# Three 16-head attentions inside an eight-block kernel: each stage of a tile set one tile further behind its scores

## The chip, the cores and the metric

The kernel runs on one core of a Trainium2 chip. The metric is the device time of one execution in microseconds (us). The engines are named as the profile names them: PE multiplies matrices, PEld is its weight load, DVE is the vector engine, ACT the scalar engine, POOL the GpSimd engine, SP the queue that starts transfers. Each runs its own list of instructions in order and waits on semaphores that the others raise.

## The reference

The input `x` has 16 batches of 64 tokens with 128 features. Eight residual blocks follow one another, four pairs of an attention and a feed-forward:

```python
x = x + _L0_xattn_ref(_layernorm(x), ctx, ctx)            # 16 heads of 8, causal
x = x + _L0_ffn_ref(...)
x = x + _L1_xattn_ref(_layernorm(x), ctx, ctx, Wq, ...)   # 16 heads of 8, projections, rotary
x = x + _L1_ffn_ref(...)
x = x + _L2_xattn_ref(_layernorm(x), ctx, ctx)            # one head of 128
x = x + _L2_ffn_ref(...)
x = x + _L3_xattn_ref(ctx, _layernorm(x), mask, ...)      # 16 heads of 8, projections, mask
x = x + _L3_ffn_ref(...)
```

The three attentions with 16 heads (in what follows attention 0, 1 and 3) compute softmax(q k / sqrt(8)) v for each head and each batch, with 64 queries and 64 keys. Everything is float32.

## The kernel before

The 1024 tokens are 8 tiles of 128 (two batches each). One function per engine, each called `attention`, walks over the tiles t with the stages of a tile set apart in time. What one tile goes through:

- POOL, `keys` (line 623): spreads the keys of tile t over the heads into one of two buffers `KX`, once the scores of tile t-2 are there.
- PE, scores `s{i}.{t}`: a mask multiplied in (L1522, attentions 0 and 3 only), then q by k (L1527), into a PSUM slot of two banks.
- DVE: the maximum of each row (L1021) and the subtraction (L1022) into `PB`, one of three buffers. The subtraction frees the PSUM slot.
- ACT: the exponential in place (L772).
- PE, `p{i}.{t}`: the probabilities turned by eight transposes (L1539) into a PSUM slot. ACT copies them out into `PT` in two halves (L780), which frees the slot.
- PE: the values, `PT` by `VX` (L1552), into one half of the accumulator bank. ACT copies the result out (L787, `OT`).
- PE: the outputs turned (L1562). DVE divides by the sum of the row (L1030, L1031, and in attention 0 L1035, which adds to `X`).

In round t, PE issues the scores of tile t, the turned probabilities of t-1, the values of t-2, the turned outputs of t-3. ACT issues in its round t the exponential of t, the copies of the probabilities of t-1, the copy of the values of t-2. DVE does tile t's maximum and subtraction and the division of tile t-3. The values of tile u wait, besides their `PT`, until DVE has divided tile u-2 (`at_out`), whose half of the accumulator they take.

Extra work is threaded in at fixed rounds. In attention 0, DVE does the statistics and scaling of the first four tiles for the next blocks. In attentions 1 and 3, ACT rounds weights into `big_r` (`upper`, L759, from round 3 on, before the round's other work). What is left of them DVE forms in attention 1 (L1006) and POOL in attention 3 (L726, in turns with the keys of tiles 4 to 7). PE turns the first four tiles' output to columns (L1574, round 7) and projects it (L1581, round 8), after which the second half follows (L1574, L1581).

PSUM has three slots that all producers take in turn, in an order that `psum_plan` (line 101) writes out: a job takes the slot of the job three places ahead of it in that list and waits until that one is read. With the order before, s.t, p.(t-1), s.(t+1), ..., a tile of probabilities takes the slot of the scores of the same tile, and scores t take that of the probabilities t-3.

Of the kernel before, what the change touches and what calls it, by code (L numbers as in the profile page):

```python
# [33 lines left out]
T = 8  # L34
# [68 lines left out]
def psum_plan():  # L103
# [9 lines left out]
    def attention(i):  # L113
        for t in range(T + 1):
            if t < T:
                job(f"s{i}.{t}", 2, 1)
            if t >= 1:
                job(f"p{i}.{t - 1}")
            if i != 0 and t == 7:
                job(f"ot{i}.0", 1, 1)  # L120
            if i != 0 and t == 8:
                job(f"out{i}.0", 1, 1)
# [128 lines left out]
def build(nc, io):  # L251
# [4 lines left out]
    with ExitStack() as ctx:  # L256
# [475 lines left out]
        def _(act):  # L732
# [28 lines left out]
            def attention(i, upper_parts=()):  # L761

                for t in range(T + 2):
                    if t == 3 and upper_parts:
                        act.wait_ge(ld_l1 if i == 1 else ld_l3, 16)
                    if upper_parts and 3 <= t < 3 + len(upper_parts):
                        upper(*upper_parts[t - 3])
                    if t < T:  # L770
                        wait_read(act, f"s{i}.{t}")
                        act.activation(PB[:, t % 3, :], PB[:, t % 3, :], ACT.Exp, scale=8.0 ** -0.5)\  # L772
                            .then_inc(at_exp, 1)
                    if 1 <= t <= T:
                        u = t - 1
                        if u >= 2:
                            act.wait_ge(ot_full, 8 * ATT[i] + u - 1)
                        for p in range(2):
                            wait_full(act, f"p{i}.{u}", p + 1)
                            act.activation(half(PT[u % 2], p), half(slot(f"p{i}.{u}"), p), ACT.Copy)\  # L780
                                .then_inc(read(f"p{i}.{u}"), 1)
                    if t >= 2:
                        u = t - 2
                        act.wait_ge(ot_full, 8 * ATT[i] + u + 1)
                        if u >= 2:
                            act.wait_ge(acc_full, ACC_COUNT[f"att{i}"] + u - 1)
                        act.activation(OT[u % 2], OT_acc[u % 2], ACT.Copy).then_inc(ot_read, 1)  # L787
                    if i != 0 and t == 7:
                        out_columns(i, 0)
# [159 lines left out]
        def _(dve):  # L949
# [58 lines left out]
            def attention(i, after, lower_parts=()):  # L1008
# [4 lines left out]
                for t in range(T + 3):  # L1013
# [10 lines left out]
                    if t >= 3:  # L1024
                        u = t - 3
# [59 lines left out]
            def attention_and_norm(i, biased, l, lower_parts, lower_columns):  # L1085
# [6 lines left out]
                attention(i, {10: first}, lower_parts)  # L1092
# [41 lines left out]
            def second_norm(p):  # L1134
# [4 lines left out]
            attention(0, {6: lambda: stats_of(1, X, 0), 7: lambda: second_norm(0),  # L1139
                          8: lambda: scale(2, XN[1], 0)})  # L1140
# [321 lines left out]
        def _(pe):  # L1462
# [50 lines left out]
            def attention(i, q, wait_q, mask, v):  # L1513
                for t in range(T + 3):
# [17 lines left out]
                    if 1 <= t <= T:  # L1532
                        u = t - 1
# [8 lines left out]
                    if 2 <= t < T + 2:  # L1542
                        u = t - 2
# [13 lines left out]
                    if t >= 3:  # L1557
                        u = t - 3
                        pe.wait_ge(ot_read, 8 * ATT[i] + u + 1)
                        for g in range(2):  # L1560
                            c = slice(128 * g, 128 * g + 128)
                            ins = pe.transpose(OR_acc[u % 2][:, c], OT[u % 2][:, c], ident)  # L1562
                        ins.then_inc(acc_full, 1)
                    if i != 0 and t == 7:
                        turned_outputs(i, 0)
                    if i != 0 and t == 8:
                        project_outputs(i, 0)
# [470 lines left out]
```

## Time and profile before

| | us |
|---|---|
| median of three runs | 722.45 (721.44 to 723.61) |
| the profiled execution, its own time | 721.96 |
| its span, first to last instruction | 720.1 |
| attention 0, first mask to the turn of the next block (L1522 to L1473) | 23.26 to 62.45 |
| attention 1, first scores to the second half's turned output (L1527 to L1574) | 103.72 to 141.70 |
| attention 3, the same from its first mask | 579.77 to 618.08 |

The three attentions hold 39.2, 38.0 and 38.3 us of the 720.1. In each of them every engine has some idle time, and the next block starts when the last tile's output is there. An idle time in the rows below stands in brackets with what ended it.

### The profile page before, as it was taken

What the parts mean: (1) busy time and instruction counts of PE and PEld (TensorE: products, weight loads), DVE (VectorE), ACT (ScalarE), POOL (GpSimd) and SP (SyncE); (2) the same over time, 40 slices, a digit from 0 to 9 for tenths busy, and PEclk for the clock granted to TensorE, in tenths of its full rate; (3) what the DMA queues carried; (4) which work ended last, traced back from release to release, by engine and by line L of the source; (5) the groups of instructions that cost most, each with busy time, mean ns of one, the idle gap of its engine ahead of it and who ended that gap; (6) DMA issues with size and microseconds to landing.
All of it is one profiled execution on the core that took longest, in us unless ns stands there. A gap on an engine that the chain in (4) does not pass through costs nothing. (4 is left out here: it accounts for less than half of the span.)

```text
span 720.1 us, 12767 instructions
## 1 busy us (share of the span) xinstructions
PE 596.9 (83%) x5205; PEld 475.4 (66%) x5205; DVE 493.5 (69%) x821; ACT 225.5 (31%) x409; POOL 317.9 (44%) x286
## 2 busy tenths in 40 slices
PE   3696777778945988979999999999897388688996
PEld 1255744566844576868898888888894334466886
DVE  3787387766466748668797977888662747576665
ACT  0265416542203442121221304040203047354440
POOL 6332134100014369659796969687506248100000
PEclk9899998969987899989999999999999789889998
DMA  9900060000000106958595959587712000008301
GB/s 274 307 2 2 1 230 1 2 1 1 1 0 0 21 11 156 246 119 210 130 249 108 257 115 238 122 208 167 185 65 113 0 1 1 1 4 310 128 32 29
DMA packets 25993, 72.89 MB, mean 101 GB/s; under 512 B 5632, under 2 KB 11504, under 8 KB 25328
## 3 DMA queue, kind: packets, MB, share of 16 engines
q1 hardware_dynamic: 23248, 65.24, 34.7%
q10 hardware_dynamic: 2688, 6.84, 3.1%
q8 instruction: 41, 0.67, 0.4%
q14 instruction: 16, 0.13, 0.1%
HBM read 66.76 MB, written 1.11 MB: 94 GB/s over the span
## 5 line engine op out<-in xcount | busy, mean ns | idle before, releaser
L1609 PEld LDWEIGHTS psum<-stage,big 128*128 128x128 f32 x1280 | 153.7, 193 | 8.4 <-DVE big L1452 2.2
L1609 PE MATMUL psum<-stage,big 128*128 128x128 f32 x1280 | 156.2, 277 | 3.2 <-DVE big L1452 1.8
L609 POOL TENSOR_TENSOR rstd<-vareps,minus_half 128x4 f32<-128x4 f32 x22 | 22.8, 1038 | 186.9 <-DVE vareps L967 186.9
L682 POOL TENSOR_TENSOR big<-big 128x512 f32<-128x512 f32 x43 | 55.1, 1282 | 9.5 <-DVE big L1311 9.4
L1311 DVE TENSOR_TENSOR big<-psum,big 128x1024 f32<-128x1024 f32 x43 | 52.4, 1220 | 7.4 <-PE psum L1486 4.0
L1484 PE MATMUL psum<-KX_r,ctxR_sb_r 128*128 128x512 f32 x128 | 55.3, 432 | 0.0
L1486 PE MATMUL psum<-KX_r,PT_r 128*128 128x512 f32 x128 | 50.8, 397 | 0.0
L1485 PE MATMUL psum<-stage_r,PT_r 128*128 128x512 f32 x128 | 50.5, 395 | 0.0
L833 ACT ACTIVATE KX_r<-stage 128x1280 fp32r<-128x1280 f32 x8 | 10.2, 1270 | 127.8 <-DMA stage<-in_w_l 127.8
L1539 PEld LDWEIGHTS psum<-consts_sb,PB 128*128 128x128 f32 x192 | 23.1, 153 | 39.5 <-ACT PB L772 34.5
L1021 DVE TENSOR_REDUCE mx<-psum 128x16 f32<-128x1024 f32 x24 | 29.3, 1222 | 24.0 <-PE psum L1527 23.9
L1473 PE MATMUL psum<-consts_sb,XN 128*128 128x128 f32 x72 | 15.8, 359 | 35.7 <-DVE XN L973 31.1
L1539 PE MATMUL psum<-consts_sb,PB 128*128 128x128 f32 x192 | 29.3, 301 | 19.1 <-ACT PB L772 19.0
L1484 PE MATMUL psum<-PT_r,stage_r 128*128 128x512 f32 x100 | 44.7, 447 | 0.0
L877 ACT ACTIVATE PB<-PB,rsum 128x64 f32<-128x64 f32 x128 | 31.5, 334 | 34.0 <-DVE rsum L1303 34.0
L623 POOL TENSOR_TENSOR KX<-KT,headcol 128x1024 f32<-128x1024 f32 x16 | 31.5, 1981 | 21.9 <-PE psum L1527 21.9
L772 ACT ACTIVATE PB<-PB 128x1024 f32<-128x1024 f32 x24 | 25.4, 1057 | 49.4 <-DVE PB L1022 49.4
L1473 PEld LDWEIGHTS psum<-consts_sb,XN 128*128 128x128 f32 x72 | 10.4, 180 | 39.7 <-issue 34.6
L676 POOL TENSOR_TENSOR QT<-QT,stage 128x1024 f32<-128x1024 f32 x8 | 18.9, 2366 | 34.7 <-DMA stage<-XT 32.3
L1324 DVE TENSOR_TENSOR big<-psum,VX 128x1024 f32<-128x1024 f32 x16 | 19.6, 1224 | 20.5 <-PE psum L1609 20.5
L683 POOL TENSOR_TENSOR big<-big 128x256 f32<-128x256 f32 x43 | 31.4, 730 | 3.4
L751 ACT ACTIVATE XT<-psum 128x512 f32<-128x512 f32 x14 | 8.3, 596 | 78.3 <-PE psum L1473 78.3
(265 smaller groups left out, 1383.0 us busy)
## 6 DMA issues: line engine op xcount, KB each, us to landing
stage<-in_w_l SPq DMA_DIRECT2D x16, 512.0 KB, 7.3
gate_ring<-kept_outputs SPq DMA_DIRECT2D x32, 256.0 KB, 8.5
VX<-kept_outputs SPq DMA_DIRECT2D x32, 256.0 KB, 4.6
stage<-in_w_l ACTq DMA_DIRECT2D x1, 4224.0 KB, 30.8
OC<-kept_outputs SPq DMA_DIRECT2D x16, 256.0 KB, 10.0
XT<-kept_outputs SPq DMA_DIRECT2D x16, 256.0 KB, 8.8
small<-kept_outputs SPq DMA_DIRECT2D x16, 256.0 KB, 8.1
PB<-kept_outputs SPq DMA_DIRECT2D x16, 256.0 KB, 6.3
```

What stands on the lines that cost most here:

```text
L623: pool.tensor_tensor(KX8[t % 2], over(src, HP, 2), over(over(headcol[:, :], S, 2), 2, 1), ALU.mult)\
L682: settle(pool.tensor_tensor(yb[:, :, 0:4, :], yb[:, :, 0:4, :], yb[:, :, 4:8, :], ALU.add))
L683: settle(pool.tensor_tensor(yb[:, :, 0:2, :], yb[:, :, 0:2, :], yb[:, :, 2:4, :], ALU.add))
L877: ins = act.activation(pb, pb, ACT.Copy, scale=rsum2[:, hp % 2, g:g + 1])
L1021: settle(dve.tensor_reduce(m, sc, AX.X, ALU.max))
L1311: dve.tensor_tensor(YG[n % 3].rearrange("p (g v) -> p g v", v=64), slot(name).rearrange("p (g v) -> p g v", v=64), over(GV[:, t, 16 * hp:1 ...
L1473: ins = pe.transpose(s[:, 128 * t:128 * t + 128], XN[LN_ROWS[l]][:, 4 * p + t, :], ident)
L1484: pe.matmul(out, w[1], x[0], start=True, stop=True, skip_group_check=True)
L1485: pe.matmul(out, w[0], x[1], start=False, stop=True, skip_group_check=True)
L1486: return pe.matmul(out, w[0], x[0], start=False, stop=True, skip_group_check=True)
L1539: ins = pe.transpose(s[:, c], PB[:, u % 3, c], ident)
L1609: ins = pe.matmul(ACC[:, 128 * t:128 * t + 128], x[:, 128 * t:128 * t + 128], w, start=first and t % 4 == 0, stop=True, skip_group_check=True)
```

## The change

The probabilities are turned two tiles behind the scores where it was one, the values come three tiles behind where it was two, the outputs and their division four where it was three. The three engines' loops and `psum_plan` are moved alike, so that the rounds of the extra DVE and PE work go up by one. In ACT's round the copies now stand ahead of the exponential. ACT's `upper` keeps its rounds 3 to 6. POOL's list is not touched. No instruction is added or taken out.

```diff
     def attention(i):
-        for t in range(T + 1):
+        for t in range(T + 2):
             if t < T:
                 job(f"s{i}.{t}", 2, 1)
-            if t >= 1:
-                job(f"p{i}.{t - 1}")
+            if t >= 2:
+                job(f"p{i}.{t - 2}")
...
-                    if t < T:
-                        wait_read(act, f"s{i}.{t}")
-                        act.activation(PB[:, t % 3, :], PB[:, t % 3, :], ACT.Exp, scale=8.0 ** -0.5)\
-                            .then_inc(at_exp, 1)
-                    if 1 <= t <= T:
-                        u = t - 1
+                    if 2 <= t < T + 2:
+                        u = t - 2
                         if u >= 2:
                             act.wait_ge(ot_full, 8 * ATT[i] + u - 1)
                         for p in range(2):
                             wait_full(act, f"p{i}.{u}", p + 1)
                             act.activation(half(PT[u % 2], p), half(slot(f"p{i}.{u}"), p), ACT.Copy)\
                                 .then_inc(read(f"p{i}.{u}"), 1)
-                    if t >= 2:
-                        u = t - 2
+                    if t >= 3:
+                        u = t - 3
...
                         act.activation(OT[u % 2], OT_acc[u % 2], ACT.Copy).then_inc(ot_read, 1)
-                    if i != 0 and t == 7:
+                    if t < T:
+                        wait_read(act, f"s{i}.{t}")
+                        act.activation(PB[:, t % 3, :], PB[:, t % 3, :], ACT.Exp, scale=8.0 ** -0.5)\
+                            .then_inc(at_exp, 1)
+                    if i != 0 and t == 8:
                         out_columns(i, 0)
...
-                    if t >= 3:
-                        u = t - 3
+                    if t >= 4:
+                        u = t - 4
                         dve.wait_ge(acc_full, ACC_COUNT[f"att{i}"] + u + 1)
...
-            attention(0, {6: lambda: stats_of(1, X, 0), 7: lambda: second_norm(0),
-                          8: lambda: scale(2, XN[1], 0)})
+            attention(0, {7: lambda: stats_of(1, X, 0), 8: lambda: second_norm(0),
+                          9: lambda: scale(2, XN[1], 0)})
...
-                    if 1 <= t <= T:
-                        u = t - 1
+                    if 2 <= t < T + 2:
+                        u = t - 2
                         name = f"p{i}.{u}"
...
-                    if 2 <= t < T + 2:
-                        u = t - 2
+                    if 3 <= t < T + 3:
+                        u = t - 3
...
-                    if t >= 3:
-                        u = t - 3
+                    if t >= 4:
+                        u = t - 4
                         pe.wait_ge(ot_read, 8 * ATT[i] + u + 1)
...
-                    if i != 0 and t == 7:
+                    if i != 0 and t == 8:
                         turned_outputs(i, 0)
```

Where it moves instructions: PE at the start of attention 0. KX0 and KX1 are the key buffers of even and odd tiles, so the rows with KX are the scores of tiles 0, 1, 2. Before:

```order
L1522 MATMUL psum<-bmask_sb 128x512 x2
L1527 MATMUL psum<-KX0,XT0 64x512 x4
L1522 MATMUL psum<-bmask_sb 128x512 x2
L1527 MATMUL psum<-KX1,XT0 64x512 x4
L1539 MATMUL psum<-consts_sb,PB 128x128 x8
L1522 MATMUL psum<-bmask_sb 128x512 x2
L1527 MATMUL psum<-KX0,XT0 64x512 x4
L1539 MATMUL psum<-consts_sb,PB 128x128 x8
L1552 MATMUL psum<-PT0,VX0 18x64 x16
```

The same place in the change:

```order
L1522 MATMUL psum<-bmask_sb 128x512 x2
L1527 MATMUL psum<-KX0,XT0 64x512 x4
L1522 MATMUL psum<-bmask_sb 128x512 x2
L1527 MATMUL psum<-KX1,XT0 64x512 x4
L1522 MATMUL psum<-bmask_sb 128x512 x2
L1527 MATMUL psum<-KX0,XT0 64x512 x4
L1539 MATMUL psum<-consts_sb,PB 128x128 x8
L1522 MATMUL psum<-bmask_sb 128x512 x2
L1527 MATMUL psum<-KX1,XT0 64x512 x4
L1539 MATMUL psum<-consts_sb,PB 128x128 x8
L1552 MATMUL psum<-PT0,VX0 18x64 x16
```

The scores of tile 2 stand ahead of the first turned probabilities (L1539) now, and those of tile 3 ahead of the second.

ACT at the start of attention 3 (the rows `PB<-PB` are exponentials, the first row the two of tiles 0 and 1; `big0_r<-stage0` is `upper`). Before:

```order
L772 ACTIVATE PB<-PB 128x1024 x2
L780 ACTIVATE PT0<-psum 128x512 x2
L772 ACTIVATE PB<-PB 128x1024
L780 ACTIVATE PT1<-psum 128x512 x2
L787 ACTIVATE small<-psum 128x256
L759 ACTIVATE big0_r<-stage0 128x1024
```

The same place in the change, where the exponential is line 786, the copies are lines 776 and 783:

```order
L786 ACTIVATE PB<-PB 128x1024 x2
L776 ACTIVATE PT0<-psum 128x512 x2
L786 ACTIVATE PB<-PB 128x1024
L759 ACTIVATE big0_r<-stage0 128x1024
L776 ACTIVATE PT1<-psum 128x512 x2
L783 ACTIVATE small<-psum 128x256
```

The first `upper` follows the exponential of tile 2 directly, ahead of the copies of tile 1's probabilities and of tile 0's values.

In the new order of PSUM jobs, s.0, s.1, s.2, p.0, s.3, p.1, ..., the probabilities of tile u take (from u = 1 to u = 5) the slot of the scores of tile u+1, and scores t take (from t = 4 on) that of the probabilities of t-4.

## Rows read from the trace of the kernel before

**Rows 1.** Stretches by time: length, busy us of PE, PEld, DVE, ACT, POOL, granted clock, DMA.

```profile
38.00:54.00 16.00, 15.40 (x250) 8.91 (x248) 14.21 (x30) 10.20 (x19) 5.58 (x4) 1.00 0.00 2
...
57.00:60.00 3.00, 3.00 (x42) 2.34 (x42) 2.06 (x12) 2.50 (x6) 0.75 (x1) 0.54 0.02 5
...
117.00:136.00 19.00, 15.27 (x254) 8.90 (x246) 17.10 (x23) 14.13 (x23) 6.52 (x3) 1.00 0.01 2
136.00:143.00 7.00, 5.02 (x91) 3.76 (x90) 3.32 (x12) 4.40 (x10) 0.00 (x0) 1.00 0.00 0
...
592.00:611.00 19.00, 16.61 (x259) 9.14 (x252) 13.34 (x18) 14.81 (x24) 14.92 (x7) 1.00 0.00 1
```

**Rows 2.** Groups of 20 to 80: xcount, busy us, mean ns, idle before by releaser.

```profile
L1021 DVE TENSOR_REDUCE mx<-psum 128x16 f32<-128x1024 f32 x8 | 9.8, 1223 | 6.0 <-PE psum L1527 5.9
...
L772 ACT ACTIVATE PB<-PB 128x1024 f32<-128x1024 f32 x8 | 8.5, 1057 | 18.8 <-DVE PB L1022 18.8
...
L1031 DVE TENSOR_TENSOR ON<-psum,rsum 128x128 f32<-128x128 f32 x8 | 2.3, 292 | 0.3
...
L1030 DVE RECIPROCAL rsum<-psum 128x16 f32<-128x16 f32 x8 | 2.0, 251 | 1.2 <-PE psum L1562 1.1
```

**Rows 3.** Timeline of attention 0: start, us, engine, work [idle before <-releaser].

```profile
29.91 1.96 PE L1539 MATMUL psum<-consts_sb,PB 128*128 128x128 f32 x8 [1.98 <-ACT PB L772]
...
41.22 1.09 PE L1539 MATMUL psum<-consts_sb,PB 128*128 128x128 f32 x8
...
43.61 1.09 PE L1527 MATMUL psum<-KX,XT 64*64 64x512 f32 x8
...
29.93 1.22 DVE L1022 TENSOR_TENSOR PB<-psum,mx 128x1024 f32<-128x1024 f32 x1
34.17 1.22 DVE L1021 TENSOR_REDUCE mx<-psum 128x16 f32<-128x1024 f32 x1 [3.02 <-PE psum L1527]
...
26.33 3.76 POOL L623 TENSOR_TENSOR KX<-ctxT_sb,headcol 128x1024 f32<-128x1024 f32 x2 [7.09 <-PE psum L1527]
```

**Rows 4.** Timeline of attention 1: PE, DVE and POOL.

```profile
110.93 1.97 PE L1539 MATMUL psum<-consts_sb,PB 128*128 128x128 f32 x8 [5.26 <-ACT PB L772]
112.83 1.99 PE L1527 MATMUL psum<-KX,QT 64*64 64x512 f32 x8
...
134.63 0.64 PE L1552 MATMUL psum<-PT,VX 128*18 128x64 f32 x32
...
135.48 0.60 PE L1574 MATMUL psum<-consts_sb,ON 128*128 128x128 f32 x4
136.49 1.09 PE L1539 MATMUL psum<-consts_sb,PB 128*128 128x128 f32 x8 [0.41 <-ACT PB L772]
...
110.95 1.23 DVE L1022 TENSOR_TENSOR PB<-psum,mx 128x1024 f32<-128x1024 f32 x1
114.91 1.23 DVE L1021 TENSOR_REDUCE mx<-psum 128x16 f32<-128x1024 f32 x1 [2.73 <-PE psum L1527]
...
124.57 1.35 DVE L1006 TENSOR_TENSOR stage_r<-stage,big_r 128x1152 fp32r<-128x1152 f32 x1
...
134.12 1.22 DVE L1022 TENSOR_TENSOR PB<-psum,mx 128x1024 f32<-128x1024 f32 x1
...
104.95 4.21 POOL L623 TENSOR_TENSOR KX<-KT,headcol 128x1024 f32<-128x1024 f32 x2 [4.54 <-PE psum L1527]
```

**Rows 5.** Timeline of attention 3: DVE, ACT and POOL.

```profile
585.22 1.22 DVE L1022 TENSOR_TENSOR PB<-psum,mx 128x1024 f32<-128x1024 f32 x1
...
610.50 1.22 DVE L1022 TENSOR_TENSOR PB<-psum,mx 128x1024 f32<-128x1024 f32 x1
...
593.70 1.07 ACT L759 ACTIVATE big_r<-stage 128x1024 fp32r<-128x1024 f32 x1
...
594.84 2.36 POOL L726 TENSOR_TENSOR stage_r<-stage,big_r 128x1024 fp32r<-128x1024 f32 x1 [3.89 <-ACT big_r L759]
...
605.52 1.91 POOL L623 TENSOR_TENSOR KX<-KT,headcol 128x1024 f32<-128x1024 f32 x1
```

More of the change, by code:

```diff
@@ L113, in attention @@
     def attention(i):
-        for t in range(T + 1):
+        for t in range(T + 2):
             if t < T:
                 job(f"s{i}.{t}", 2, 1)
-            if t >= 1:
-                job(f"p{i}.{t - 1}")
-            if i != 0 and t == 7:
+            if t >= 2:
+                job(f"p{i}.{t - 2}")
+            if i != 0 and t == 8:
                 job(f"ot{i}.0", 1, 1)
-            if i != 0 and t == 8:
+            if i != 0 and t == 9:
                 job(f"out{i}.0", 1, 1)
@@ L761, in attention @@
             def attention(i, upper_parts=()):
-                for t in range(T + 2):
+                for t in range(T + 3):
                     if t == 3 and upper_parts:
@@ L1008, in attention @@
             def attention(i, after, lower_parts=()):
-                for t in range(T + 3):
+                for t in range(T + 4):
                     if t < T:
@@ L1090, in first @@
                     stats_of(l, X, 0)
-                attention(i, {10: first}, lower_parts)
+                attention(i, {11: first}, lower_parts)
                 scale(l, X, 0)
@@ L1513, in attention @@
             def attention(i, q, wait_q, mask, v):
-                for t in range(T + 3):
+                for t in range(T + 4):
                     if t < T:
@@ L1563, in attention @@
                         ins.then_inc(acc_full, 1)
-                    if i != 0 and t == 7:
+                    if i != 0 and t == 8:
                         turned_outputs(i, 0)
-                    if i != 0 and t == 8:
+                    if i != 0 and t == 9:
                         project_outputs(i, 0)
```

## The prediction

> **What bounds the kernel now.** First the stretches by time [rows 1], since what holds the kernel differs by stage. In the dense middle of attention 0 (38 to 54) PE is busy for 15.40 of 16 us and DVE for 14.21: a better order can give little there. In the middle of attention 1 (117 to 136) DVE leads with 17.10 of 19 us. In attention 3 (592 to 611) PE has 16.61, POOL 14.92, DVE 13.34 of 19. Then the groups [rows 2]: DVE's maxima of attention 0 wait 5.9 us for PE's scores, and its last divisions 1.1 us for PE's outputs. Then the timelines, which show where these waits lie. In attention 0 it is 3.02 us ahead of tile 2, because PE first waits 1.98 us for the first exponential in order to turn tile 0, and the scores of tile 2 stand behind that [rows 3]. Attention 1 has the same with 2.73 us on DVE and 5.26 us on PE [rows 4]. In attention 3 POOL waits 3.89 us for ACT's first `upper` and then has a list without a gap [rows 5]. So the gaps lie at the starts, and the middles are nearly full.
>
> **What the change removes, adds and moves.** The count of instructions stays, so every term is idle time. PE's turned probabilities no longer wait for the exponential of the tile just scored. In place of that wait, by the slot order, the probabilities of tile u wait until DVE has subtracted tile u+1. That comes one exponential (1.06 us [rows 2]) ahead of the event that held the same place, so the new wait is the milder. Queued behind it on PE are the values of u-1, the outputs of u-2 and the scores of u+3, and for those DVE waits.
>
> *Attention 0.* Of the 5.9 us of DVE's waits for scores, 1.1 belong to tile 0, ahead of anything the change touches; with 1.1 for the last outputs [rows 2], 5.9 us can be had at most. Tile 2: DVE is free at 29.93 + 1.22 = 31.15, and the tile's keys are there at about 26.33 + 1.9 = 28.2, half of POOL's 3.76 us for two [rows 3]. Mask and scores take about 1.6 us at the full clock and 3.0 at the lower one, where scores cost 1.99 [rows 4]: done by 29.8 or 31.2, so the 3.02 us go. What stays: the scores of tile 3 stand behind the turned probabilities of tile 0, 1.96 us as they ran here and 1.09 at the full clock [rows 3]. DVE needs 2.4 us per tile for its two passes of 1.22 and waits for these scores between 0 and 1.9 us; I take 1.2, nearer the lower clock, which the row shows. For tile 4 PE has 2.39 us from the turned probabilities to the next scores (41.22 to 43.61) and 1.09 of scores [rows 3], without an output yet some 3.3 us against DVE's 2.4: 0.9 stays. From tile 5 on PE (2.39 + 1.09, 3.5 at most) and DVE (2.4 and three steps of 0.25 to 0.29 with their signals [rows 2], 3.4) balance. At the end I leave 0.5 for two waits on POOL's square roots. Gain 5.9 - 1.2 - 0.9 - 0.5 = **3.3 us**, between 2.6 and 4.5 by the bounds of the first wait. PE's last values wait for DVE, so the next block's first turn, at 62.45, comes with it.
>
> *Attention 1.* DVE is free for tile 2 at 110.95 + 1.23 = 112.18; the tile's keys are there at about 107.1 (half of 4.21 us after 104.95) and its scores 2 us later even at the lower clock [rows 4]. So the 2.73 us go. PE turns tile 0 at 110.93 as before, and at the lower clock (1.97) tile 3's scores (1.99) end at 114.8: DVE, free at 114.6, waits 0.3, and 0.5 more for tile 4, which begins at 117.7. From there DVE has no gap: three tiles of 2.4 us, three divisions of 0.57 [rows 2] and two splits of 1.3 (L1006 [rows 4]) put the maximum of tile 7 at 129.2 and the end of its subtraction at 131.6, where it was 134.12 + 1.22 = 135.34: 3.7 us sooner. **The end grows.** The values of tile 5 now wait for the division of tile 3, which stands behind the subtraction of tile 7 on DVE. Behind these values PE has the outputs of tile 4, the turned columns (L1574) and only then the probabilities of tile 7. From the end of the subtraction to those it is 0.57 of division, 0.15 of signal and 1.45 from the start of the values to the end of the columns (134.63 to 136.08), 2.1 in all, where it was 136.49 - 135.34 = 1.15 [rows 4]. So 0.9 goes back, and what follows is as long as it was. Net 3.7 - 0.9 = 2.8; DVE's steps overlap by a few hundredths each, and I take **3.0 us** (2.4 to 3.8).
>
> *Attention 3.* From tile 5 on the scores wait for keys. POOL's list of splits (2.36) and keys (1.91) runs on from 594.84, and its start is set by the first `upper` on ACT at 593.70 [rows 5], which stands behind three copies. In the change it follows the exponential of tile 2 at once. DVE can start tile 2 at 585.22 + 1.22 = 586.44 [rows 5], has subtracted at 588.9, the exponential ends at 590.0, `upper` at 591.0, and POOL starts at 591.05: 3.8 us sooner, with the same work behind it. Tile 4's keys are long done by then, and POOL needs each later `upper` 4.2 us after the one before. The end grows as in attention 1: the subtraction of tile 7, whose end was 611.72, is 3.8 us sooner, and 0.8 goes back. **3.0 us** (2 to 3.8).
>
> Each next block's first PE work waits for these last tiles, so the gains reach it. ACT's order costs nothing by itself, as ACT is busy for 10.20 of 16, 14.13 of 19 and 14.81 of 19 us [rows 1]; if its cover were gone, each exponential would come later by the three copies that stood behind it, and it has a round in hand for that.
>
> The sum against the profiled execution: 721.96 - 3.3 - 3.0 - 3.0 = **712.7 us**. That execution lies 0.5 under the median, within the spread of the runs.
>
> **The rivals.** *PE's clock falls in the dense parts (slower).* The new wait on a slot comes in every round. If PE's short stops let the granted clock fall to 1.2 GHz, probabilities cost 1.96 for 1.09 [rows 3] and scores 1.99 for 1.09 [rows 4], in all some 3 us more per tile. The gain of 9.3 is gone with three such tiles of 24, and from four on the kernel is slower; with five it takes 728. Against it: in all three dense stretches the clock was 1.00 [rows 1], though PE stopped in every other round, and the stops get shorter. The Trainium skill, page TensorE: Matmul & The Clock Gate, section "A second HAM failure mode: psum-queue depth-cycling", tells of a kernel in which PE's short stops while it cycled through PSUM made the clock swing; by that rule this rival would happen, and the rows of the dense stretches speak against it.
>
> *The wait only changes its name.* If the subtraction holds PE as long as the exponential did, the starts still gain (3.0 - 1.2 in attention 0, 2.7 - 0.8 - 0.9 in attention 1, 3.0 through POOL in attention 3) and the middles nothing: 5.8, or 716.2. For it: DVE's waits in attention 0 repeat after tile 2, 5.9 - 1.1 - 3.0 = 1.8 us over three tiles [rows 2, 3]. Against it: the 1.06 us. The Trainium skill, page Perfetto Trace Analysis, section "Optimization Strategy", says that a gap which repeats can mean too little PSUM for the next tile; the number of slots stays at three, so by it the gap stays, and this time comes out.
>
> *The ends run at the lower clock.* At the end of attention 0 the clock was 0.54 (57 to 60), at that of attention 1 it stayed 1.00 (136 to 143) [rows 1]. In the change PE stops in the ends for DVE's divisions. Probabilities, values, outputs and columns of the last tiles at the lower clock take some 2.3 us more in each of attentions 1 and 3: 717.3.
>
> *The starts keep the full clock.* Tile 2's scores fill part of PE's 1.98 and 5.26 us of idle time [rows 3, 4]. If the clock then stays up, the 1.2 of attention 0 and the 0.8 of attention 1 come on top: 710.7.
>
> *It does nothing.* Each next block waits for something else. No row shows such a wait; 720 to 722.
>
> **How the numbers follow.** Forecast 712.7 (711 to 715): 0.57. The starts at the full clock: 0.13. The ends at the lower clock: 0.11. The wait with a new name: 0.08. Nothing: 0.06. Slower by the clock: 0.05. A measurement of this kernel can tell about 0.3%, or 2.2 us, from no change; the first four cases are faster by more. So faster 0.89, same 0.06, slower 0.05. The range takes in these four and the bounds of the terms: 709.5 to 717.5.
>
> **What would show it right or wrong.** In attentions 0 and 1 DVE's maximum of tile 2 follows the subtraction of tile 1 without a wait, and the waits ahead of tiles 3 and 4 stay under 2 us. In attention 3 the first `upper` starts where the third exponential ends, and POOL's first split 3.8 us sooner relative to the first mask. The lengths of the attentions, 39.2, 38.0 and 38.3, become about 35.9, 35.0 and 35.3 us. At the ends of 1 and 3 the values of tile 5 wait for DVE. It is wrong if the granted clock in the dense stretches is under 1.00, if DVE's waits for scores come back at tiles 5 to 7, or if the attentions get shorter and the blocks behind them longer.

## The result, and the profile after

The changed kernel took 715.22 us (median of 4, 711.73 to 716.32) where the kernel before took 722.98 beside it: ratio 0.9887, 95% interval 0.9848 to 0.9927. Measured again it took 714.18 (6 runs) against 721.97, ratio 0.9895 (0.9865 to 0.9924). So it is 7.8 us faster by the medians (5.3 to 11.0 by the intervals of the two ratios), where the forecast said 9.3 under the profiled execution of before. The time lies in the range.

The profiled execution of the changed kernel took 716.32 us, span 714.5. The attentions, read as in the table of before:

| us | before | after |
|---|---|---|
| up to attention 0's first mask | 23.26 | 25.32 |
| attention 0 | 39.19 | 35.65 |
| from there to attention 1's first scores | 41.27 | 42.78 |
| attention 1 | 37.98 | 35.20 |
| from there to attention 3's first mask | 438.07 | 438.10 |
| attention 3 | 38.31 | 35.15 |
| from there to the end | 102.0 | 102.3 |

The attentions are 3.54, 2.78 and 3.16 us shorter, 9.48 in all. The feed-forward block behind attention 0 is 1.5 us longer, and in this execution all work began 2.06 us later; `x` landed later in it, ahead of anything that the change touches (in the other twelve executions the first mask starts at 22.95 to 23.90). Together with the last stretches that is the 5.6 us between the spans.

DVE's waits, groups of 20 to 80, which answer to [rows 2]:

```profile
L1021 DVE TENSOR_REDUCE mx<-psum 128x16 f32<-128x1024 f32 x8 | 9.8, 1222 | 2.9 <-PE psum L1527 2.7
...
L1552 PE MATMUL psum<-PT,VX 128*18 128x64 f32 x256 | 5.5, 232 | 3.6 <-DVE ON L1031 3.6
...
L1030 DVE RECIPROCAL rsum<-psum 128x16 f32<-128x16 f32 x8 | 2.0, 250 | 0.1
```

The wait for scores fell from 6.0 to 2.9 and that for outputs from 1.2 to 0.1. (Two more executions of the kernel before, e11 and e12 below, have 4.1 and 4.4 for the 6.0.) The middle line is the wait that grew: PE's values stand 3.6 us for DVE's divisions, where it was 0.8. Where the idle time of attention 0 lies now, by the timeline (start, us, engine, work, [idle before <-releaser]); to be read against [rows 3]:

```profile
33.57 1.21 DVE L1021 TENSOR_REDUCE mx<-psum 128x16 f32<-128x1024 f32 x1
...
58.94 1.06 PE L1552 MATMUL psum<-PT,VX 128*18 128x64 f32 x32 [2.75 <-DVE ON L1031]
...
63.05 2.05 PE L1635 MATMUL psum<-XT,stage 128*128 128x512 f32 x2 [1.02 <-ACT XT L808]
64.89 1.91 PE L1638 MATMUL psum<-consts_sb,XN 128*128 128x128 f32 x8
67.68 3.75 PE L1650 MATMUL psum<-big,stage 128*128 128x128 f32 x16 [0.87 <-ACT big L811]
```

The maximum of tile 2 (33.57) follows without a wait. At the end of the attention PE stops for 2.75 us ahead of the last values, and the next block's matmuls behind it run at half speed. The kernel before had 0.77 at that place, and there L1635, L1638 and L1650 took 1.10, 1.05 and 2.02. But it had a stop of the same size one step sooner, ahead of the last turned probabilities:

```profile
56.94 1.72 PE L1539 MATMUL psum<-consts_sb,PB 128*128 128x128 f32 x8 [2.70 <-ACT PB L772]
```

So the stop is not new: it ends 2.0 us ahead of the next block's first turn, where it ended 5.5 us ahead. The stretches by time (length, busy us of PE, PEld, DVE, ACT, POOL, granted clock, DMA) against [rows 1]:

```profile
40.00:56.00 16.00, 15.17 (x278) 9.68 (x276) 14.76 (x34) 12.02 (x22) 4.33 (x3) 1.00 0.01 2
56.00:62.00 6.00, 3.25 (x42) 2.26 (x40) 5.30 (x25) 0.65 (x2) 1.01 (x1) 0.68 0.01 3
62.00:72.00 10.00, 8.11 (x32) 6.81 (x32) 7.52 (x26) 4.42 (x10) 5.26 (x4) 0.51 0.00 1
117.00:134.00 17.00, 14.48 (x257) 9.22 (x249) 14.69 (x21) 13.12 (x24) 4.88 (x2) 1.00 0.01 2
134.00:140.00 6.00, 4.68 (x90) 3.50 (x88) 2.94 (x11) 2.72 (x7) 0.00 (x0) 1.00 0.00 0
586.00:606.00 20.00, 16.99 (x273) 9.91 (x277) 14.09 (x19) 16.27 (x25) 14.92 (x7) 1.00 0.01 2
```

All three dense stretches and the end of attention 1 have a granted clock of 1.00. Behind attention 0 it is 0.51: nearly all at 1.2 GHz. Attention 1 has only small waits at its start, and the one at its end that was forecast (against [rows 4]):

```profile
114.94 1.22 DVE L1021 TENSOR_REDUCE mx<-psum 128x16 f32<-128x1024 f32 x1 [0.34 <-PE psum L1527]
118.22 1.22 DVE L1021 TENSOR_REDUCE mx<-psum 128x16 f32<-128x1024 f32 x1 [0.81 <-PE psum L1527]
...
132.52 0.64 PE L1552 MATMUL psum<-PT,VX 128*18 128x64 f32 x32 [0.49 <-DVE ON L1031]
```

In attention 3 the first `upper` follows the third exponential, and POOL's list starts at once and has no gap (against [rows 5]):

```profile
586.14 1.06 ACT L786 ACTIVATE PB<-PB 128x1024 f32<-128x1024 f32 x1 [0.36 <-DVE PB L1022]
587.11 1.04 ACT L759 ACTIVATE big_r<-stage 128x1024 fp32r<-128x1024 f32 x1
...
588.23 2.37 POOL L726 TENSOR_TENSOR stage_r<-stage,big_r 128x1024 fp32r<-128x1024 f32 x1 [3.77 <-ACT big_r L759]
```

From the first mask to POOL's first split it is 588.23 - 577.05 = 11.18 us, where it was 594.84 - 579.77 = 15.07: 3.9 sooner.

### The profile page after: what moved, and what is told of

It reads as the page before. It is cut to its first block and busy times, and to the rows that moved or that the text cites. A ratio compares the mean times of both kernels' runs of the same rounds, so it can differ in the third digit from the quotient of the medians.

```text
span 714.5 us, 12767 instructions
## 1 busy us (share of the span) xinstructions
PE 594.4 (83%) x5205; PEld 476.0 (67%) x5205; DVE 493.3 (69%) x821; ACT 226.0 (32%) x409; POOL 318.3 (45%) x286
## 3 DMA queue, kind: packets, MB, share of 16 engines
HBM read 66.76 MB, written 1.11 MB: 95 GB/s over the span
## 5 line engine op out<-in xcount | busy, mean ns | idle before, releaser
L1473 PE MATMUL psum<-consts_sb,XN 128*128 128x128 f32 x72 | 15.7, 359 | 35.8 <-DVE XN L973 30.6
L1539 PEld LDWEIGHTS psum<-consts_sb,PB 128*128 128x128 f32 x192 | 22.2, 147 | 22.2 <-issue 14.3
L1473 PEld LDWEIGHTS psum<-consts_sb,XN 128*128 128x128 f32 x72 | 10.6, 181 | 39.6 <-issue 33.9
L751 ACT ACTIVATE XT<-psum 128x512 f32<-128x512 f32 x14 | 8.3, 596 | 79.8 <-PE psum L1473 79.8
L1539 PE MATMUL psum<-consts_sb,PB 128*128 128x128 f32 x192 | 27.3, 288 | 6.5 <-DVE PB L1022 3.6
```

The lines of the kernel that those rows point to most:

```text
L1473: ins = pe.transpose(s[:, 128 * t:128 * t + 128], XN[LN_ROWS[l]][:, 4 * p + t, :], ident)
L1539: ins = pe.transpose(s[:, c], PB[:, u % 3, c], ident)
```

## The experiments

Two questions were open. Which part of the change makes the gain, the distances or ACT's order? And why did 9.5 us of shorter attentions come out as 7.8? My theory A: the parts add, and PE's stop at the end of attention 0 sends the block behind it to the lower clock. The rivals stand in the expectations.

Most experiments are built on a copy of the changed kernel in which the distance is a parameter `D` for each attention (1 is new, 0 is old, ACT's order goes with it), so their line numbers are up to 30 higher; in the code below its other parameters are written out. For every profiled execution, in us, read like the table above; the half block is from attention 0's end to the turn (L1473) of the second half of the feed-forward's rows, with the granted clock of that stretch:

| execution | attention 0 | half block (clock) | to attention 1 | attention 1 | middle | attention 3 | rest |
|---|---|---|---|---|---|---|---|
| before | 39.19 | 12.28 (1.00) | 28.99 | 37.98 | 438.07 | 38.31 | 102.0 |
| before, e11 | 38.11 | 14.62 (0.66) | 27.79 | 37.96 | 438.56 | 38.36 | 101.9 |
| before, e12 | 37.66 | 12.29 (1.00) | 27.81 | 37.96 | 438.53 | 38.29 | 102.3 |
| changed | 35.65 | 15.01 (0.64) | 27.77 | 35.20 | 438.10 | 35.15 | 102.3 |
| changed, e5 | 34.94 | 13.59 (0.80) | 27.78 | 34.93 | 439.08 | 35.17 | 103.4 |
| e1, new in attention 0 only | 35.57 | 14.97 (0.64) | 27.78 | 37.97 | 438.93 | 38.32 | 102.2 |
| e2, new in 1 and 3 only | 39.16 | 12.27 (1.00) | 28.95 | 36.20 | 440.71 | 35.14 | 101.3 |
| e3, filler in attention 0 | 34.93 | 12.91 (0.87) | 28.93 | 36.21 | 441.90 | 35.59 | 101.8 |
| e4, late `upper` | 34.54 | 14.73 (0.65) | 27.77 | 35.04 | 439.21 | 37.03 | 101.9 |
| e6, exponential first | 37.33 | 13.72 (0.79) | 27.77 | 37.02 | 440.71 | 37.59 | 101.3 |
| e7, ACT's order only | 37.30 | 13.70 (0.77) | 28.96 | 38.21 | 442.22 | 37.54 | 101.3 |
| e8, more filler | 35.18 | 12.34 (1.00) | 27.80 | 34.86 | 440.25 | 35.58 | 99.8 |
| e9, still more | 35.44 | 12.34 (1.00) | 27.81 | 35.07 | 438.17 | 35.15 | 102.6 |
| e10, filler on before | 37.23 | 13.70 (0.76) | 27.79 | 37.98 | 438.79 | 37.14 | 101.2 |

**e1 and e2: the parts apart.**

```diff
-D = {0: 1, 1: 1, 3: 1}
+D = {0: 1, 1: 0, 3: 0}    (e1)
+D = {0: 0, 1: 1, 3: 1}    (e2)
```

> Only attention 0 has the new order; attentions 1 and 3 have that of before. Theory A (attention 0 gets 3.5 us shorter, but its end lets PE's clock fall, and the block behind it, up to attention 1, gives 1.5 us back): 2.0 us faster than before, about 720.5, with the first mask of attention 0 to the first scores of attention 1 at 78.4 us (before 80.5) and a granted clock near 0.5 in the 10 us behind attention 0. Theory B (the shortfall against the forecast is the landing of the first inputs, which was 2 us later in the profiled run by chance; the gain of attention 0 reaches attention 1 whole): 3.3 to 3.5 us faster, 77.0 us over the same stretch.

> Attentions 1 and 3 have the new order, attention 0 that of before. Both theories: 38.0 to 35.2 and 38.3 to 35.15 us, 5.9 us faster, and the block behind attention 0 as before (clock 1.00 in its first 10 us). Theory A has then 5.9 + 2.0 = 7.9 for the whole change, as was measured (7.8); theory B 9.3.

Against 721.53, e1 has a ratio of 0.996 (0.9939 to 0.9981) and e2, with 716.69, one of 0.9911 (0.988 to 0.9943). The new distance shortens exactly the attentions that have it. By the ratios attention 0 brings 2.9 us (1.4 to 4.4) and the other two 6.4 (4.1 to 8.7); the whole change brings 7.6 or 8.2 by its two ratios. The parts add within the intervals, which are too wide to tell the 3.3 of the forecast for attention 0 from the 2.0 of theory A.

**e3: PE kept at work in its stop.** Three matmuls of 128x512 whose results nobody reads (the profile shows each as two), in front of the wait ahead of attention 0's last values.

```diff
+FILL = 3
...
+                        if i == 0 and u == T - 1:
+                            filler = take(pe, "x.1.0")
+                            for n in range(FILL):
+                                pe.matmul(filler[:, 0:512], ident, half(ctxT, n % 2), start=True, stop=True)
                         if u >= 2:
                             pe.wait_ge(at_out, 8 * ATT[i] + u - 1)
```

> The whole change, and three matmuls of 128x512 whose result nobody reads, in PE's wait ahead of the last values of attention 0 (2.75 us idle in the changed kernel). They add work and change no output. Theory A: the clock stays at its upper level over the end of attention 0, the first 10 us behind it show 1.00 for 0.51, and the block's second half starts some 2.7 us sooner; what is left at attention 1 lies between 0.3 and 2.7 us, so 8 to 10.5 us faster than before. Theory B: no change against the changed kernel, 7.8 us faster than before, or slower if the filler delays the values.

712.68 us against 721.53 (0.988, 0.9851 to 0.9909), 8.9 under. The timeline of PE at that place:

```profile
53.99 2.74 PE L1563 MATMUL psum<-ctxT_sb,consts_sb 128*128 128x512 f32 x6
56.81 0.64 PE L1569 MATMUL psum<-PT,VX 128*18 128x64 f32 x32
...
60.30 1.69 PE L1652 MATMUL psum<-XT,stage 128*128 128x512 f32 x2 [1.02 <-ACT XT L820]
61.79 1.92 PE L1655 MATMUL psum<-consts_sb,XN 128*128 128x128 f32 x8
64.57 2.02 PE L1667 MATMUL psum<-big,stage 128*128 128x128 f32 x16 [0.87 <-ACT big L823]
```

The stop is filled, the sixteen matmuls take 2.02 again where they took 3.75, and the half block 12.91. With e8 and e9 below, which have the same filler, three executions have a granted clock of 0.87 to 1.00 over the half block, and the four with the new order and no filler 0.64 to 0.80. So the block behind is held by PE's clock, and work in the stop keeps the clock up, as far as seven executions can tell. That the change lowered it is not shown: in e11, the kernel before with its stop of 2.70 one step sooner, the clock of the half block is 0.66. Whether e3 is faster than the changed kernel is not settled: the intervals overlap, and against the first execution of the changed kernel attention 1 is 1.0 us longer and the middle stretch 3.8, where neither edit has a part. For attention 1 the granted clock differs: from 12.7 to 14.7 us behind its first scores it is 0.50 in e3 and e2 and 1.00 in the other five with the new order there (changed, e4, e5, e8, e9), and DVE waits 2.25 us for tile 4 in those two, 0.46 to 0.81 in these five.

**e4: what sets attention 3.** ACT's `upper` moved from the head of its round to behind the copies.

```diff
                     if t == 3 and upper_parts:
                         act.wait_ge(ld_l1 if i == 1 else ld_l3, 16)
-                    if upper_parts and 3 <= t < 3 + len(upper_parts):
-                        upper(*upper_parts[t - 3])
...
                         act.activation(OT[u % 2], OT_acc[u % 2], ACT.Copy).then_inc(ot_read, 1)
+                    if upper_parts and 3 <= t < 3 + len(upper_parts):
+                        upper(*upper_parts[t - 3])
```

> The whole change, but ACT's roundings of weights (upper, L759) in attentions 1 and 3 stand behind the round's copies, where they stood before, and no longer ahead of them. If attention 3 is set by POOL's list, which starts at the first rounding: that comes later by three copies, 1.45 us, attention 3 takes 36.6 us for 35.15 and the kernel 1.4 us more than the changed one; attention 1 stays, as DVE takes its roundings 4 us after they are done. If attention 3 gained by the earlier scores alone: no change against the changed kernel.

717.25 against 721.53 (0.9943, 0.992 to 0.9966). Attention 3 takes 37.03 instead of 35.15 and attention 1 stays at 35.04. POOL and DVE in attention 3:

```profile
587.24 2.38 POOL L729 TENSOR_TENSOR stage_r<-stage,big_r 128x1024 fp32r<-128x1024 f32 x1 [5.02 <-ACT big_r L762]
...
596.26 2.37 POOL L729 TENSOR_TENSOR stage_r<-stage,big_r 128x1024 fp32r<-128x1024 f32 x1 [0.61 <-ACT big_r L762]
...
593.28 1.22 DVE L1032 TENSOR_REDUCE mx<-psum 128x16 f32<-128x1024 f32 x1 [3.00 <-PE psum L1539]
```

POOL starts its list 1.25 us later (a wait of 5.02 for 3.77), waits 0.61 more ahead of its third split, and DVE's wait for tile 5 grows from 1.75 to 3.00: the `upper` that came sooner is 1.9 us of the 3.16 that attention 3 gained. Where the other 1.3 come from, e10 shows. By medians the edit costs more than the 1.9 of the profile: 4.3 us under the kernel before is 3.5 less than the change brings.

**e5 to e7: the distances without ACT's order, and the order without the distances.** e5 is the changed kernel again.

> The changed kernel itself, on the same chip as the next three. Theory A (attentions 3.5, 2.8 and 3.2 us shorter, some 1.5 us paid back in the feed-forward block behind attention 0): 7 to 8.5 us under the kernel before, and in its profile again a TensorE stop of over 2 us ahead of attention 0's last values and a granted clock of about 0.5 to 0.6 in the ten us behind them. Theory B (that stop and clock were an accident of one profiled run): a first half of the feed-forward block near the 12.3 us of before, and 9 us or more under it.

714.18 against 721.97. The stop is there again (2.75 us ahead of the last values), the half block took 13.59 at a granted clock of 0.80: in between the two theories' figures. The lower level behind attention 0 is no accident of one execution, but how long it lasts differs from one to the next: here the sixteen matmuls of L1650 took 2.02 with no filler.

e6:

```diff
-                    if d == 0:
-                        exponential(t)
+                    exponential(t)
                     if 1 + d <= t < T + 1 + d:
...
-                    if d == 1:
-                        exponential(t)
```

> All three attentions with the new distances, but ScalarE does the exponential ahead of the two copies and the outputs' copy, as before the change. Theory A (a copy that stands behind the next tile's exponential delays the outputs' copy by that exponential, about 1.06 us, and with it the division on VectorE): a part of the gain is lost, about 0.3 us a tile in attention 0 and 0.65 in attention 1; attentions of about 37.5, 38 and 37 us, and 3 to 5 us under the kernel before. Theory B (the larger distances alone do it, the copies' place is free): attentions within 0.5 us of 35.65, 35.20 and 35.15, and 7 to 8.5 us under.

720.59 (0.9998, 0.9969 to 1.0027): no difference from before. Attentions of 37.33, 37.02 and 37.59 are near what theory A said, but even the 3 us that it left did not come out; the middle stretch is 2.2 to 2.6 us longer than in the kernel before, and why is open. The timeline of attention 0 shows the mechanism, and it is another than I had written (the copy of the outputs):

```profile
34.24 1.06 ACT L772 ACTIVATE PB<-PB 128x1024 f32<-128x1024 f32 x1 [1.33 <-DVE PB L1030]
35.20 1.06 ACT L786 ACTIVATE PT<-psum 128x512 f32<-128x512 f32 x2
...
36.41 0.64 PE L1561 MATMUL psum<-PT,VX 128*18 128x64 f32 x32 [1.00 <-ACT PT L786]
...
38.70 1.22 DVE L1029 TENSOR_REDUCE mx<-psum 128x16 f32<-128x1024 f32 x1 [2.11 <-PE psum L1536]
```

The copies of the probabilities stand behind an exponential, so PE waits 1.00 us for them ahead of the values, the next scores stand behind those values, and DVE waits 2.11 us for tile 4, where it waits 1.04 in the changed kernel.

e7, the same edit the other way round, with `D` all 0 and the exponential behind the copies:

```diff
-D = {0: 1, 1: 1, 3: 1}
+D = {0: 0, 1: 0, 3: 0}
...
-                    if d == 0:
-                        exponential(t)
...
-                    if d == 1:
-                        exponential(t)
+                    exponential(t)
```

> The old distances (probabilities turned one tile behind the scores), but ScalarE's copies ahead of the next exponential. Theory A (the old distance makes these copies wait for the exponential just done and TensorE's turn of it, so that putting them first moves that wait ahead of the next exponential): no gain, attentions within 1.5 us of 39.2, 38.0 and 38.3, time within 3 us of the kernel before on either side. Theory B (ScalarE's order is what held VectorE's tiles): attentions 2 us or more shorter each, 5 us or more under.

720.7 (0.9992, 0.9966 to 1.0018): theory A, though attention 0 with 37.30 lies 1.9 under the 39.2; e12 has 37.66 with nothing changed. In attention 1 (ACT, then DVE):

```profile
112.22 0.60 ACT L785 ACTIVATE PT<-psum 128x512 f32<-128x512 f32 x1 [1.20 <-PE psum L1548]
...
115.05 1.22 DVE L1029 TENSOR_REDUCE mx<-psum 128x16 f32<-128x1024 f32 x1 [2.73 <-PE psum L1536]
```

With the old distance the copy has to wait 1.20 us for the transposes of the exponential just done, and DVE's 2.73 us ahead of tile 2 stay to the hundredth. **So neither half of the change is worth anything that can be measured alone; together they are worth 7.8 us.** As the rows read, the distance gives the copies something that is ready, and the order lets them use it.

**e8 to e10: filler in other waits.** The same filler ahead of row turns (`rows_to_columns(n, p)`):

```diff
+FILL_X = {(2, 1): 2, (3, 0): 2, (3, 1): 1, (8, 0): 2, (8, 1): 1}                            (e8)
+FILL_X = {(2, 1): 2, (3, 0): 2, (3, 1): 1, (6, 1): 2, (7, 0): 11, (8, 0): 2, (8, 1): 1}     (e9)
...
                 s = take(pe, name)
+                for k in range(FILL_X.get((n, p), 0)):
+                    pe.matmul(s[:, 0:512], ident, half(ctxT, k % 2), start=True, stop=True)
                 pe.wait_ge(xn_ready[p], l + 1)
```

> The kernel of e3 (three filler matmuls whose results nobody reads, in TensorE's wait ahead of attention 0's last values), with such fillers also ahead of the row turns that wait for VectorE's normalised rows: two in the 2.07 us wait ahead of attention 1, two and one in the 1.89 and 1.65 us waits behind attention 1, two and one in those of 1.89 and 1.36 us behind attention 3. Theory A (what e3 gained in the feed-forward block was given back because the blocks behind attentions 1 and 3 then began at the lower level): attentions as in e3 or up to 1 us shorter, middle stretch 438 to 440 us instead of 441.9, and 10 to 13 us under the kernel before. Theory B (the blocks behind are held by VectorE or by weights, not by TensorE's clock): as e3, 8 to 9.5 us under. Theory C (the fillers run at the lower level, 1.8 us for two, and push out the turns): 4 to 7 us under.

> The kernel of e8 with eleven more filler matmuls in TensorE's 11.4 us wait ahead of the row turns for attention 3, and two in the 1.72 us wait ahead of the feed-forward's first half there. In e8 the granted clock fell to 0.50 in that long wait, and the turns, the projection and the first mask matmuls behind it ran at the lower level (1.09 against 0.63 us, 3.62 against some 1.9). Theory A (the lower level behind a wait delays attention 3): turns at 0.63 us, the middle stretch 2 to 4 us shorter than e8's 440.25, and 12 to 15 us under the kernel before. Theory B (VectorE and the other engines set the start of attention 3 anyway): as e8, 10 to 11 us under. Theory C (eleven fillers overrun the wait): the turns later than in e8, 6 to 10 us under.

e8 took 711.57 us (0.9869, 0.9834 to 0.9903), 10.4 under, at the low edge of theory A; the half block is back at 12.34 with a granted clock of 1.00, and the rest behind attention 3 is 99.8. Its middle stretch, 440.25, is a little over the 438 to 440. There PE stands 11.40 us ahead of attention 3 and begins it at half speed; e9 filled that too. The turns in e8, and the filler and the turns in e9:

```profile
568.21 1.09 PE L1488 MATMUL psum<-consts_sb,XN 128*128 128x128 f32 x4 [11.40 <-DVE XN L986]
```

```profile
556.72 9.61 PE L1485 MATMUL psum<-ctxT_sb,consts_sb 128*128 128x512 f32 x22
568.20 0.66 PE L1488 MATMUL psum<-consts_sb,XN 128*128 128x128 f32 x4 [1.88 <-DVE XN L986]
```

The turns take 0.66 for 1.09 and the middle is 2.1 shorter, as theory A said. But the rest was 102.6, and the whole 713.27 against 722.5 (0.989, 0.9843 to 0.9938): no gain over e8, and 2.8 us short of the least that theory A named. Where e9 loses it again is open. e8 has the lowest median of all kernels here, 2.6 us under the changed kernel on the same chip, but their intervals overlap.

e10 is e9's filler with `D` all 0 and without the three in attention 0.

> The old distances and ScalarE's old order, with all fillers of e9 but the three in attention 0 (before, that wait is not there). Tells whether the gain of the changed kernel and that of the fillers add. Theory A (they are separate: fillers shorten the blocks behind waits, the change the attentions): attentions 39.2, 37 to 38 and 38.3 us as before, middle stretch and tail shorter by what e9 shows, 3 to 6 us under the kernel before. Theory B (what the change brings is only the clock, so that fillers give the same without it): 8 us or more under. Theory C (fillers bring nothing without the change): within 2 us of it.

719.15 against 722.5 (0.9962, 0.9937 to 0.9986), theory A: filler is worth some 3 us without the change, and does not bring what the change brings. One length is not as theory A had it: attention 3 takes 37.14 for 38.3. In the kernel before the granted clock falls once more at its start, so that the scores of tile 2 take 1.99 us there and 1.09 here; over the whole of attention 3 it is 0.96 in before, e11 and e12 and 1.00 in e10 and in the changed kernel. These scores, and POOL's first split in e10:

```profile
586.92 1.99 PE L1527 MATMUL psum<-KX,QT 64*64 64x512 f32 x8
```

```profile
585.53 1.09 PE L1543 MATMUL psum<-KX,QT 64*64 64x512 f32 x8
...
592.55 2.36 POOL L731 TENSOR_TENSOR stage_r<-stage,big_r 128x1024 fp32r<-128x1024 f32 x1 [3.89 <-ACT big_r L764]
```

The first fence is the kernel before, the second e10. POOL's list starts 592.55 - 578.64 = 13.91 us behind the first mask (15.07 before, 11.18 changed). So about 1.2 us of the gain of attention 3 go with the clock and 1.9 with `upper` (e4).

**e11 and e12: the kernel before, profiled twice more.** e12 is `D` all 0, the same program.

> The kernel before itself, profiled once more, to see how much of attention 0's 39.2 us belongs to the kernel and how much to the one profiled execution. In two other kernels with the old distances (e7, e10) the granted clock rose at another moment, attention 0 took 37.2 to 37.3 us and the first half of the feed-forward block behind it 13.7. Theory A (the kernel's own): 3.02 us ahead of tile 2, attention 0 at 39.2, the half block at 12.3. Theory B (the moment at which the clock rises differs from execution to execution): a wait of about 0.9 us ahead of tile 2, attention 0 at 37.2 to 37.5, the half block near 13.7. Their sum is 51.5 by A and 51.0 by B.

> The same program of before, from a source that has the distances as parameters set to their old values: a third profiled execution of it. Theory A and theory B as for the run ahead of this one (39.2 and 12.3 against 37.2 and 13.7); one of each among the three executions also speaks for B.

They took 722.48 and 719.98 us. The start of attention 0 in e12, PE and DVE:

```profile
29.91 1.09 PE L1551 MATMUL psum<-consts_sb,PB 128*128 128x128 f32 x8 [1.44 <-ACT PB L772]
...
32.55 1.22 DVE L1032 TENSOR_REDUCE mx<-psum 128x16 f32<-128x1024 f32 x1 [1.39 <-PE psum L1539]
```

Against [rows 3]: the same turn at the same 29.91 took 1.96 us there and 1.09 here, and DVE's wait ahead of tile 2 is 1.39 for 3.02. e11 has 1.39 too. The 3.02 us of the profile were partly one execution's clock. But the 0.9 that I expected by theory B is not there either, and the half block was 14.62 in e11 and 12.29 in e12. In e11 the stop at the end of attention 0 and the sixteen matmuls in the block behind it:

```profile
55.10 1.97 PE L1539 MATMUL psum<-consts_sb,PB 128*128 128x128 f32 x8 [2.70 <-ACT PB L772]
...
68.18 3.61 PE L1650 MATMUL psum<-big,stage 128*128 128x128 f32 x16 [0.87 <-ACT big L811]
```

From 55 to 71 us its granted clock is 0.50. So the slow block behind attention 0, which looked like a price of the change, came in one of three executions of the kernel before as well. Whether it comes more often or lasts longer with the change is not settled by so few: the granted clock of the half block is 0.64 to 0.80 in the four executions with it and no filler there, and 1.00, 0.66, 1.00, 1.00, 0.77 and 0.76 in the six with the old distance in attention 0 (before, e11, e12, e2, e7, e10). Attentions 1 and 3 are the same in all three executions within 0.1 us.

## Why the prediction was right, and where it was off

*Direction and mechanism: right.* PE's turn of tile 0 no longer stands ahead of tile 2's scores, and DVE's waits of 3.02 and 2.73 us are gone. The lengths agree: 35.9, 35.0 and 35.3 forecast, 35.65, 35.20 and 35.15 measured. For attentions 0 and 3 that is in part luck, as two terms of attention 0 were off in opposite ways and a part of attention 3 came from the clock.

*Attention 1: right in size.* 3.0 forecast; against 37.96 to 37.98 the changed order has 35.20, 34.93 and 35.04, and 36.20 in e2: 1.8 to 3.0. Waits of 0.3 and 0.5 were forecast ahead of tiles 3 and 4, 0.34 and 0.81 came. The values of tile 5 wait for DVE (0.49).

*Attention 3: right in size, with one cause of two.* 3.0 forecast, 3.16 measured. `upper` stands where it was put, POOL is 3.9 us sooner for 3.8, and e4 takes 1.9 of the gain away by moving `upper` alone. The other 1.2 are the lower clock at its start, which the change no longer has and e10 does not have either; the prediction did not name it.

*Attention 0: the terms that were mis-sized.* "Gain 5.9 - 1.2 - 0.9 - 0.5 = 3.3 us" is near the length that the profile shows (3.54), and probably too large for the kernel. Two of its terms are wrong: "so the 3.02 us go" counts 1.6 us too many, since that wait is 1.39 in e11 and e12, and the 1.2 left for tile 3 did not come, as DVE has no wait there in any of the seven executions with the new distance and order. The 0.9 for tile 4 came as 1.04 and the 0.5 for POOL's square roots as 0.62. And "Each next block's first PE work waits for these last tiles, so the gains reach it" leaves out the clock: the block does wait, but how fast it then runs differs. From attention 0's first mask to attention 1's first scores, which takes in both, old distances with no filler took 80.46, 80.52, 77.76 and 80.38 (before, e11, e12, e2; the sum of three columns), 79.8 in the mean; the changed order took 78.43, 76.31, 78.32 and 77.04 (changed, e5, e1, e4), 77.5. That is 2.3 us for the 3.3, with 2.8 us between executions of one program; e1 measured 2.9 with an interval of 1.4 to 4.4, which holds the 3.3 too. With 2.3, some 2.6 for attention 1 (the mean of its four values) and 3.2 for attention 3 the sum is 8.1, and 7.8 was measured. The forecast of 9.3 itself lies inside both intervals of the ratio.

*ACT's order.* "ACT's order costs nothing by itself" holds (e7), but the prediction never said that the gain hangs on it. e6 shows that it does.

*The rivals.* The clock in the dense parts did not fall: 1.00 in all three, though PE's turned probabilities now wait for DVE in several rounds. The Trainium skill, page TensorE: Matmul & The Clock Gate, section "A second HAM failure mode: psum-queue depth-cycling", tells of another kernel in which such stops made it swing; taken as a rule for this one, it does not hold, as these rows show. The ends at the lower clock did come, but in attention 0, for which the rival had no price and where the kernel before had them too (0.54 in 57 to 60), and not in 1 and 3 (1.00 in 134 to 140). The starts kept the full clock in part: the 1.2 of attention 0 did not come, the 0.3 and 0.5 of attention 1 did, and in attention 3, for which this rival had no price, the clock stayed up. The wait under a new name is there in part: tile 4 of attention 0 waits 1.04 us, and its waits from tile 3 on fell only from 1.9 to 1.4. By time alone this rival's 716.2 is not excluded, as it lies inside both intervals; against it stands attention 1, with 1.8 to 3.0 us for the 1.0 that it left. That nothing happens is excluded by both intervals. That the attentions get shorter and the block behind longer was named as what would make the prediction wrong, and it did so by 1.5 us in the first profiled execution of the changed kernel and by 0.1 in e5; but e11 is 1.1 longer there with nothing changed.

## What to carry to other kernels

Here, setting a consumer one step further back helped only because each engine's list also took the ready work first, and neither was worth anything alone: try the two together before dropping either. Price a gain at the start of the work that follows, and look at the granted clock there: if TensorE stood still just before, the next block may run at 1.2 GHz. Before a single wait of 3 us is written into a sum, or a slow block is put down to a change, read it in a second profiled execution of the kernel before.

## What the runs showed of the hardware

- How long the half block behind attention 0 takes follows the granted clock of that stretch over all fourteen executions: 12.3 us at 1.00, 12.9 at 0.87, 13.6 at 0.80, 14.6 at 0.66, 15.0 at 0.64. The instructions are the same. The stretch behind it, up to attention 1, took 28.9 to 29.0 us where its granted clock was 0.94 (before, e2, e3, e7) and 27.8 where it was 1.00 (the other ten).
- The level that a stretch gets differs between executions of one program: 1.00 in before and e12, 0.66 in e11. Of the 23 runs of the kernel before that stand beside e5, the shortest (717.93 us) had a mean granted clock of 0.94 and the longest (727.36) one of 0.915.
- Near the end of attention 0 PE stops for 2.7 us in both kernels, and about the end of that stop the granted clock falls (it is 0.50 from 57.4 to 60 us in before, from 55 to 71 in e11, from 58.3 to 71 in the changed kernel). With filler in the stop it was 1.00 from 50 to 70 us in e8 and e9.
- The middle stretch, which no edit but the filler of e8 to e10 touched, took 438.1 to 442.2 us. That it is longer in some of the kernels with shorter attentions is seen, its cause was not tried.
- Four scalings of `XN` on DVE took 1.11 us, and 4.29 where POOL built keys at the same time, in the kernel before and in the changed one alike. No experiment took them apart. The changed kernel, DVE and POOL:

```profile
65.03 1.11 DVE L973 TENSOR_SCALAR XN<-X,meanvar,rstd 128x128 f32<-128x128 f32 x4 [1.12 <-POOL rstd L609]
68.79 4.29 DVE L973 TENSOR_SCALAR XN<-XN,meanvar,rstd 128x128 f32<-128x128 f32 x4 [1.12 <-POOL rstd L609]
...
68.72 3.76 POOL L623 TENSOR_TENSOR KX<-KT,headcol 128x1024 f32<-128x1024 f32 x2
```
